# A sample mixer kernel: the inverse transform in full fp32 with z as weight, and the order of the fill

**Profile.** One profiled execution on the slowest core, in us unless ns is written; L12 is line 12 of the kernel. 1 busy time (PEld: TensorE's weight loads), 2 busy tenths in 40 slices (PEclk: granted clock), 3 DMA queues, 4 the chain that ended last, 5 costly groups with the idle time before them and its releaser, 6 DMA issues.

```text
span 201.4 us, 4217 instructions
## 1 busy us (share of the span) xinstructions
PE 184.9 (92%) x1444; PEld 178.3 (89%) x1444; DVE 167.5 (83%) x389; ACT 115.7 (57%) x261; POOL 111.4 (55%) x119
## 2 busy tenths in 40 slices
PE   5799888886999999999999999999999996999990
PEld 5587677785999999999999999999999986998990
DVE  0649989998799789997999799979999799557853
ACT  2467474667056973599257925795459734861800
POOL 1178939999381756367455737283718344741211
PEclk9999999999999999999999999999999999999998
DMA  3994012000110005000500023000300030010101
GB/s 122 288 419 177 0 32 77 0 5 0 54 50 3 0 7 156 0 3 0 146 14 2 2 68 92 0 3 1 104 5 0 2 107 0 0 52 3 54 0 52
DMA packets 7130, 10.56 MB, mean 52 GB/s; under 512 B 707, under 2 KB 5062, under 8 KB 6854
## 3 DMA queue, kind: packets, MB, share of 16 engines
q1 hardware_dynamic: 7110, 10.31, 15.5%
HBM read 8.21 MB, written 2.10 MB: 51 GB/s over the span
## 4 chain that ended last, share of the span: by engine, by line
PE 66%; DVE 12%; POOL 8%; issue 6%; DMA 2%; ACT 2%; SPq 1%; POOLq 0%; DVEq 0%; ACTq 0%
PE bank L300 15%; PE bank L304 8%; PE bank L453 7%; PE bank L454 6%; PE bank L457 6%; PE bank L502 5%; PE bank L503 5%; PE bank L511 5%; POOL w_lo L1064 3%; POOL h_lo L1051 2%; DMA ssm<-ssmT_in 2%; DVE acc L762 2%; PE bank L445 1%; PE bank L425 1%; DVE MG L811 1%
## 5 line engine op out<-in xcount | busy, mean ns | idle before, releaser
L1058 POOL TENSOR_TENSOR rstd<-var_eps,mhalf 128x2 f32<-128x2 f32 x15 | 11.0, 735 | 54.9 <-DVE var_eps L861 54.9
L1051 POOL TENSOR_TENSOR h_lo<-h_f,h_hi 128x512 fp32r<-128x512 f32 x28 | 36.5, 1317 | 5.3 <-ACT h_hi L656 5.3
L654 ACT ACTIVATE h_f<-bank,cols 128x256 f32<-128x256 f32 x64 | 30.6, 485 | 9.2 <-PE bank L457 9.0
L453 PE MATMUL bank<-x1T_hi,w_hi 128*128 128x256 f32 x128 | 33.1, 284 | 1.9 <-DVE r L896 1.7
L454 PE MATMUL bank<-x1T_hi,w_lo 128*128 128x256 f32 x128 | 32.9, 282 | 0.0
L502 PE MATMUL bank<-w_hi,h_hi 128*128 128x256 f32 x128 | 31.9, 287 | 0.0
L503 PE MATMUL bank<-w_lo,h_hi 128*128 128x256 f32 x128 | 31.3, 282 | 0.0
L762 DVE SCALAR_TENSOR_TENSOR acc<-bank,cols,acc 128x255 f32<-128x255 f32 (+1 forms) x64 | 26.5, 472 | 1.6 <-ACT acc L603 1.6
L656 ACT ACTIVATE h_hi<-bank,cols 128x256 fp32r<-128x256 f32 x56 | 27.6, 493 | 0.0
L453 PEld LDWEIGHTS bank<-x1T_hi,w_hi 128*128 128x128 f32 x128 | 24.1, 188 | 2.3 <-issue 1.8
L457 PE MATMUL bank<-x1T_lo,w_hi 128*128 128x256 f32 x128 | 24.3, 281 | 0.0
(11 more groups left out here) (125 smaller groups left out, 502.8 us busy)
## 6 DMA issues: line engine op xcount, KB each, us to landing
x_f<-u_in SPq DMA_DIRECT2D x8, 256.0 KB, 3.0
w_f<-w_in SPq DMA_DIRECT2D x2, 1024.0 KB, 7.9
u_f<-uT_in SPq DMA_DIRECT2D x7, 256.0 KB, 3.3
out<-r SPq DMA_DIRECT2D x7, 256.0 KB, 3.3
wqkv_f<-wqkvT_in SPq DMA_DIRECT2D x3, 256.0 KB, 4.5
tables<-tables_in SPq DMA_DIRECT2D x1, 320.0 KB, 4.8
ssm<-ssmT_in SPq DMA_DIRECT2D x1, 256.0 KB
h_f<-uT_in SPq DMA_DIRECT2D x1, 256.0 KB, 5.5
```

The lines of the kernel that those rows point to most:

```text
L453: pe.matmul(HID[g][:, j, :], w1_hi[:, fs[k]], x1T_hi[:, k, :], start=k == 0, stop=False)
L654: last = act.activation(h_f[:, g, j, :], HID[g][:, j, :], ACT.Gelu_apprx_tanh, bias=bias)
L1051: pool.tensor_tensor(h_lo[:, 2 * g:2 * g + 2, :], h_f[:, g, :, :], h_hi[:, 2 * g:2 * g + 2, :], ALU.subtract).then_inc(h_lo_done, 1)
```

**Starting point.**

| what | value |
|---|---|
| median of 3 runs | 205.3 us (204.7 to 209.11) |
| the profiled execution | 203.87 us, its span 201.4 us |
| TensorE busy | 184.9 us (92%), 1444 records |
| VectorE busy | 167.5 us (83%) |
| ScalarE busy | 115.7 us (57%) |
| GpSimd busy | 111.4 us (55%) |
| mean granted TensorE clock | 0.996 of full speed |

**Reference program.**

```python
q, k, v = u @ Wq.T + bq, u @ Wk.T + bk, u @ Wv.T + bv      # then channels x positions
q = dwconv(q, convq_w, convq_b); k = dwconv(k, convk_w, convk_b)   # 3 taps, causal
kv = k * v
y = irfft(rfft(kv, n=2*L) * rfft(ssm_kernel, n=2*L), n=2*L)[..., :L]
y = (y + kv * D_skip) * q
x1 = layernorm(u + y.T @ Wo.T + bo)
h  = gelu(x1 @ w1 + b1)                    # 256 -> 1024, every position is selected
out = layernorm(x1 + (h @ w2 + b2) * sigmoid(x1 @ router_weight + router_bias))
```

**Change tried.**

- The inverse transform of every sample is made in plain fp32, with z as the weight (stationary) and the table as the moving factor. It gives the transposed form (channels x positions) at once, in bank 3. The splits of z, the copy of Y and its transposes are gone, and only half of the tables is split.
- Columns 0 and 1 of the convolved q and k are computed from PSUM by VectorE in operations of their own, in place of a correction afterwards.
- In the fill ScalarE and GpSimd split the weights in another order: some w2 and wo parts come earlier, GpSimd waits for z before some, and VectorE's first shifted tap comes ahead of both z sums.
- `project(2, which=(0,))` runs ahead of `forward32(1)`. The last two samples use another set of banks for the hidden values and no longer wait for r2 ahead of the first.
- The first loads are issued ahead of the counter increments of the sync block, and eight warm-up matmuls in place of six run on a tile of their own, which VectorE clears first.

```diff
--- before.py
+++ after.py
...
@@ -129,11 +126,11 @@
         u1_f = h_f[:, 3, :, :]
         kvT_f = h_f[:, 2, :, :]
         X = [bank[0], bank[1]]
-        Y = bank[2]
         YT = ATT = X1T = bank[3]
         KPS, QPS = bank[5], bank[6]
         VPS = KVT = bank[4]
         HID = [bank[7], bank[0], bank[1], bank[5]]
+        HID_LAST = [bank[5], bank[0], bank[1], bank[6]]
         FFN = [bank[7], bank[2]]
         FILT = [bank[7], bank[3]]
 
...
@@ -188,8 +184,12 @@
 
 
         started = [(u_hi_done, FILL), (u_lo_done, FILL), (kvT_lo_done, FILL),
-                   (z_hi_done, 2), (z_lo_done, 2), (y2_hi_done, 1), (y2_lo_done, 1), (r2_ready, 2), (score_ready, 2), (h_lo_done, NG), (ffn_ready, 2), (gate_ready, 1), (tanh_done, 1),
+                   (y2_hi_done, 1), (y2_lo_done, 1), (r2_ready, 2), (score_ready, 2), (h_lo_done, NG), (ffn_ready, 2), (gate_ready, 1), (tanh_done, 1),
                    (shift_done[1], 1), (out_ready, 2), (stored, 16)]
+
+        def hid(s, g):
+
+            return (HID if s < S - 2 else HID_LAST)[g]
 
         def after(eng, s, n):
 
@@ -234,8 +234,6 @@
 
         @block.sync
         def _(sp):
-            for done, one in started:
-                sp.sem_inc(done, one)
             sp.dma_start(u_f[:, :, :], uT[0]).then_inc(ld_u, 16)
             sp.dma_start(wqkv_f[:, 0, :], wqkvT[:, 0, :]).then_inc(ld_wqkv[0], 16)
             sp.dma_start(cols[:, :], cols_in).then_inc(ld_cols, 16)
@@ -245,6 +243,8 @@
             sp.dma_start(ssm[:, :, :], ssmT).then_inc(ld_ssm, 16)
             sp.dma_start(wqkv_f[:, 2, :], wqkvT[:, 2, :]).then_inc(ld_wqkv[2], 16)
             sp.dma_start(u1_f, uT[1]).then_inc(ld_u1, 16)
+            for done, one in started:
+                sp.sem_inc(done, one)
 
             def load_u(s):
                 sp.wait_ge(u_hi_done, s)
@@ -307,7 +307,7 @@
             def keep_warm(bank, count):
 
                 for _ in range(count):
-                    pe.matmul(bank[:, 0, 0:P], sel_f[:, :], sel_f[:, :], start=True, stop=True)
+                    pe.matmul(bank[:, 0, 0:P], warm[:, :], warm[:, :], start=True, stop=True)
 
             def tab(n):
                 return tab_hi[:, n * P:(n + 1) * P], tab_lo[:, n * P:(n + 1) * P]
@@ -369,18 +369,21 @@
                         last = pe.matmul(X[b][:, n, :], tables[:, n * P:(n + 1) * P], kvT_f[:, b, :], start=True, stop=True)
                     last.then_inc(X_ready, 1)
 
-            def inverse32(s):
-
+            def inverse(s):
+
+                if s == 0:
+                    pe.wait_ge(filt_set, 1)
                 pe.wait_ge(z_ready, 2 * s + 2)
-                for b in range(NT):
-                    for n in range(2):
-                        last = pe.matmul(Y[:, b, :], tables[:, (2 + n) * P:(3 + n) * P], z[:, n, b, :], start=n == 0, stop=n == 1)
+                for e in range(KD):
+                    for b in range(NT):
+                        for n in range(2):
+                            last = pe.matmul(YT[:, e, b * P:(b + 1) * P], z[:, n, b, e * P:(e + 1) * P],
+                                             tables[:, (2 + n) * P:(3 + n) * P], start=n == 0, stop=n == 1)
                 last.then_inc(y_ready, 1)
 
             def attention_out32(s):
 
                 pe.wait_ge(ld_wo, 16)
-                pe.wait_ge(filt_set, 1)
                 pe.wait_ge(y2_ready, s + 1)
                 for t in range(NT):
                     for e in range(KD):
@@ -398,32 +401,15 @@
             def forward(s):
 
                 pe.wait_ge(kvT_hi_done, s + 1)
+                if s == FILL:
+                    pe.wait_ge(tab_hi_done, 1)
+                    pe.wait_ge(tab_lo_done, 1)
                 after(pe, mul_done, 2 * s)
                 for b in range(NT):
                     for n in range(2):
                         last = product(X[b][:, n, :], [(*tab(n), kvT_hi[:, b, :], kvT_lo[:, b, :])],
                                        late=(kvT_lo_done, s + 1) if b == n == 0 else None)
                     last.then_inc(X_ready, 1)
-
-            def inverse(s):
-
-                pe.wait_ge(z_hi_done, 2 * s + 2)
-                if s == 1:
-                    pe.wait_ge(tab_hi_done, 1)
-                    pe.wait_ge(tab_lo_done, 1)
-                after(pe, y_kept, s)
-                after(pe, r2_ready, 2 * s)
-                for b in range(NT):
-                    last = product(Y[:, b, :], [(*tab(2 + n), z_hi[:, n, b, :], z_lo[:, n, b, :]) for n in range(2)],
-                                   late=(z_lo_done, 2 * s + 2) if b == 0 else None)
-                last.then_inc(y_ready, 1)
-
-            def transpose_y(s):
-                pe.wait_ge(y_kept, s + 1)
-                for e in range(KD):
-                    for b in range(NT):
-                        last = pe.transpose(YT[:, e, b * P:(b + 1) * P], y[:, b, e * P:(e + 1) * P], ident)
-                last.then_inc(yT_ready, 1)
 
             def attention_out(s):
...
@@ -445,26 +431,28 @@
                         last = pe.transpose(X1T[:, k, t * P:(t + 1) * P], x1[s % 2][:, t, k * P:(k + 1) * P], ident)
                 last.then_inc(x1T_ready, 1)
 
-            def hidden(g, j, hi=True, lo=True):
+            def hidden(s, g, j, hi=True, lo=True):
 
                 fs = [slice(k * DFF + (2 * g + j) * P, k * DFF + (2 * g + j + 1) * P) for k in range(KD)]
                 if hi:
                     for k in range(KD):
-                        pe.matmul(HID[g][:, j, :], w1_hi[:, fs[k]], x1T_hi[:, k, :], start=k == 0, stop=False)
-                        pe.matmul(HID[g][:, j, :], w1_lo[:, fs[k]], x1T_hi[:, k, :], start=False, stop=False)
+                        pe.matmul(hid(s, g)[:, j, :], w1_hi[:, fs[k]], x1T_hi[:, k, :], start=k == 0, stop=False)
+                        pe.matmul(hid(s, g)[:, j, :], w1_lo[:, fs[k]], x1T_hi[:, k, :], start=False, stop=False)
                 if lo:
                     for k in range(KD):
-                        last = pe.matmul(HID[g][:, j, :], w1_hi[:, fs[k]], x1T_lo[:, k, :], start=False, stop=k == KD - 1)
+                        last = pe.matmul(hid(s, g)[:, j, :], w1_hi[:, fs[k]], x1T_lo[:, k, :], start=False, stop=k == KD - 1)
                     return last
 
             def hidden_bank(s, g, mid, front):
                 if s == 0:
                     pe.wait_ge(w1_hi_done, g + 1)
                     pe.wait_ge(w1_lo_done, g + 1)
-                if g == 0:
+                if g == 0 and front:
                     pe.wait_ge(r2_ready, 2 * s + 1)
                 elif g == 3 and front:
                     pe.wait_ge(conv_step[0], 4 * (s + 2) + 4)
+                elif g == 3 and mid:
+                    pe.wait_ge(conv_step[1], 4 * S)
                 elif g in (1, 2) and mid:
                     pe.wait_ge(mul_done, 2 * (s + 1) + 2)
 
@@ -473,17 +461,17 @@
                 pe.wait_ge(x1T_hi_done, s + 1)
                 for g in range(2):
                     hidden_bank(s, g, mid, front)
-                    hidden(g, 0, lo=False)
+                    hidden(s, g, 0, lo=False)
                 pe.wait_ge(x1T_lo_done, s + 1)
                 for g in range(2):
-                    hidden(g, 0, hi=False)
-                    hidden(g, 1).then_inc(hid_ready, 1)
+                    hidden(s, g, 0, hi=False)
+                    hidden(s, g, 1).then_inc(hid_ready, 1)
 
             def ffn_up(s, mid, front, pairs):
                 for g in pairs:
                     hidden_bank(s, g, mid, front)
-                    hidden(g, 0)
-                    hidden(g, 1).then_inc(hid_ready, 1)
+                    hidden(s, g, 0)
+                    hidden(s, g, 1).then_inc(hid_ready, 1)
 
             def ffn_down_hi(s, t, mid, pairs=range(NG)):
 
@@ -492,8 +480,6 @@
                 pe.wait_ge(b2_set, 1)
                 pe.wait_ge(sel_set, 1)
                 pe.wait_ge(r2_ready, 2 * s + t + 1)
-                if t == 1 and mid:
-                    pe.wait_ge(y_kept, s + 2)
                 ts = slice(t * P, (t + 1) * P)
                 for f in range(2 * pairs[0], 2 * pairs[-1] + 2):
                     if f % 2 == 0:
@@ -513,10 +499,14 @@
                 pe.matmul(FFN[t][:, 0, :], sel[:, :], b2_hi[:, :], start=False, stop=True).then_inc(ffn_ready, 1)
 
             def body(i, mid=True, front=True, load=True, first=False):
-                if front:
+                if first:
+                    project(i + 2, which=(1,))
+                elif front:
                     project(i + 2, which=(0,))
                 transpose_x1(i)
-                if front:
+                if first:
+                    project(i + 2, which=(2,))
+                elif front:
                     project(i + 2, which=(1, 2))
                 else:
                     keep_warm(KVT, 2)
@@ -524,7 +514,6 @@
                     ffn_up_first(i, mid, front)
                     inverse(i + 1)
                     ffn_up(i, mid, front, pairs=range(2, NG))
```

(145 more changed lines are left out.)

**After the run.** The edit saved 3.6% of the run time.

The changed kernel takes 197.37 us (median of 5 runs, 196.69 to 198.31), against 204.93 us before: a ratio of 0.9635, 95% interval 0.9588 to 0.9682. It is faster by 3.7%.

A forecast was written before the change was run, and what follows sets the result against it. TensorE was taken to set the time from 58 us, GpSimd to bound the fill before. 205.3 - 0.5 (steady samples) - 4 (fill with start) - 2.5 (end) = 198.3 us, range 195.8 to 201.3 us.

The forecast's parts named there:

- the steady samples: In each sample's inverse, 1.8 us in place of 1.8 to 1.9 us: about -0.1 us a sample, -0.5 us together.
- the fill: Before 58 us, bound by GpSimd: weight splits moved into its idle gap, h_lo earlier; with the start, -4 us.
- the end: End of the kernel: most of TensorE's waits, 1.7 us for r2 and 1.6 us for z_lo, removed: -2.5 us.
- This cap: In the fill, VectorE, busy 5.00 of 5 us from 35 to 40 us, lets through about 3.2 of some 5 us.
- The start: Start of the kernel: first load moved ahead of the counter increments, about -0.8 us, counted within the fill's -4 us.
- The strongest way to the other side: Each inverse: fp32 records with fresh weights at 0.24 us, 2 us more, about 212 us; slower by over 2%: 0.03.

**Why the prediction was right in its sum, and where its terms were wrong.**

The prediction was 198.3 us (195.8 to 201.3), the sum of -0.5 us in the steady samples, -4 us in the fill and -2.5 us at the end. 197.37 us was measured. The total, the direction and the place of the main gain were right; all three terms had wrong sizes, one a wrong sign, and their errors nearly cancel. That the total came within 1 us is in good part luck.

**The main cause** is the fill: TensorE no longer stops in the stretch from the transposes of x1(0) to those of x1(1), which went from 25.73 to 20.38 us, 5.35 of the 6.7 us by which the span fell. 1.4 us of it is one projection moved ahead of the mark; most of the rest is the waits for GpSimd's h_lo, the low part of the hidden values (1.7 us), and one for z_lo, the low part of z, which the new inverse doesn't need (1.6 us). The order in which GpSimd and ScalarE split the weights weighs most: with that order alone put back, the changed kernel took 203.93 us, a ratio of 0.9938 to the kernel before in place of 0.9635. That run took back the order, the waits for z and ScalarE's halves together, so it doesn't say which of these weighs how much, and about 2 us of its rise of 6.6 us is clock, by the estimate below. No run added the new order alone to the kernel before.

**The fill was put at -4 us and is -6.5 us** (-1.1 us to x1(0), -5.35 us behind it). The mechanism was as forecast: GpSimd's idle 3.38 us ahead of its first work on x1 are filled with the low parts of weights (0.18 us are left), and h_lo starts 6.7 us earlier, where some 5 us had been expected. Three things were missed in the size:
- TensorE's wait of 1.6 us for z_lo was counted with the end. On the timeline it ends at 40.90 us, in the fill: the waits view gives totals over the whole span, and no time of the wait had been looked up. With the old inverse put back alone (199.06 us) that wait came back at the same 1.6 us, and the fill lost 2.8 us.
- Of the 5 us that h_lo could come earlier only 3.2 us were let through, because VectorE was busy 5.00 of 5 us from 35 to 40 us in the kernel before. This cap was not there: most of that busy time was VectorE held up beside GpSimd. A sum for z took 1.78 us at 35.70 us, beside GpSimd's splits, and 0.68 us in the changed kernel, where GpSimd waits for z; with GpSimd's old order put back it took 1.78 us again. The two z_lo took 3.45 us at 37.40 us and 1.30 us a sample later. An estimate from these rows: 1.10 us and 2.15 us, some 3 us of the time from 35 to 41 us.
- A TensorE that stops can lose its clock as well. With the old order of splits the granted clock fell to 0.50, the lower of the two levels (1.2 GHz), behind the waits for h_lo, from 48 to 54 us, and TensorE issued 12 records in 2 us in place of 19. An estimate from these rows: 7 of 19 records less over the some 5 us in which it was busy, about 2 us on top of the waits. The Trainium skill, in "TensorE: Matmul & The Clock Gate", section "HAM oscillation — how this bites in real kernels", describes a kernel in which each wait for a load between two groups of matmuls lets the clock fall back, so that the next group starts cold. The trace agrees in kind, with 0.50 at 50 to 54 us, but behind four shorter waits with matmuls between them, the longest 1.2 us. The profiled executions of before and after both stay at the upper level there, so their difference of 6.7 us holds none of this.

**The steady samples were put at -0.1 us each and are +0.19 us** (21.55 to 21.74 us), so +0.75 us over four where a gain had been forecast. The price of the work was right: the old inverse and its four transposes took 1.45 and 0.44 us, 1.89 us in all, and the sixteen records of the new one 1.79 us, where 1.8 us had been read from four warm-up records late in the kernel. What failed is the step from a sum of durations to a period: it put the pauses at nothing. The four transposes of y stood between the last hidden values and their use, and gave ScalarE 0.44 us for the last gelu. Without them TensorE pauses 0.09 us for it and 0.17 us for h_lo. That is 0.26 us of pauses against 0.10 us of saved work, +0.16 us by the rows where +0.19 us was measured. A run with only the inverse moved behind these hidden values, so that it stands where the transposes had stood, brought the period to 21.45 us with the same sixteen records. That is the gain of 0.1 us that had been forecast. The pauses are the cause.

**The end was put at -2.5 us and is -1.0 us**: -1.5 us between x1(6) and x1(7), +0.5 us in the sample before. The wait of 1.7 us for r2, which VectorE makes from the bank that the hidden values need, was read rightly: with the old banks put back alone, the stretch went from 16.67 to 18.09 us. The rest of the forecast was the wait for z_lo, which isn't there. The +0.5 us has the same pauses as a steady sample, and a longer wait for x1(6) (0.67 us in place of 0.30 us). It too hangs on where the inverse stands: with the inverse moved behind the hidden values that wait was gone and the stretch took 20.19 us, 0.4 us less than before the change. By what path the place of the inverse delays x1(6) was not followed. From x1(1) to x1(6) the later place gives 2.1 us in all (105.97 us in place of 108.08 us), which the change as made leaves unused.

**The start was put at -0.8 us, from earlier loads and with no row of the trace named, and is -1.1 us, but not for the reason given alone.** With only the earlier loads and the new warm-up, x1(0) came at 35.81 us, 3.35 us later than before. GpSimd's first operations had also moved forward, on top of VectorE's correction of the edge columns, which took 3.36 us in place of 0.15 us. With the edge columns computed from PSUM added to it, x1(0) came at 31.45 us. The prediction had counted these edge operations as nothing; they are what makes the earlier start safe.

**The strongest way to the other side** was that fp32 records with fresh z weights take 0.24 us each, 2 us more an inverse and about 212 us in all. It did not come about. The twelve warm-up records it was read from ran at the very start of the kernel; sixteen such records of the changed kernel take 3.78 us there, and the sixteen of an inverse 1.79 us. The row that was nearest in state, four records late in the kernel, was the right one to price with.

**What to carry to other kernels.**

- A wait in a table of totals needs its time before it enters a sum by stretches: one row of the timeline would have moved 1.6 us from the end to the fill.
- Where a reorder fills an engine's idle gap, follow what that engine does next up to the one that waits for it. And where TensorE is the limit, work taken from between two dependent groups should be replaced by other work: here the inverse itself, put in that place, took away the pauses.
- An early start can be a loss. Check what each earlier operation now runs beside, above all small VectorE operations with both inputs in SBUF beside a GpSimd stream. A VectorE that is busy all the time may be held up for most of it; compare each record with the same operation elsewhere in the trace.

**What the runs showed of the hardware.**

- A VectorE `tensor_tensor` of 128 x 4 elements with both inputs in SBUF took 3.36 us beside GpSimd's 128 x 512 and 128 x 256 operations and 0.15 us just ahead of them. It ended 0.03 us after the last of several GpSimd operations that followed each other without a gap, and not after the one under way when it began. The form with one input in PSUM (128 x 2 elements) showed 0.34 us for two, at 23.78 us in the changed kernel, in the middle of GpSimd's w_lo operations from 22.53 to 25.03 us. The Trainium skill, "SBUF — State Buffer", section "Who interferes with whom", states that a VectorE instruction with two SBUF inputs contends with a GpSimd instruction that reads SBUF, and one with at most one SBUF input, outside the two-port modes, does not; of the two-port modes it says that the one that issues first has the shared ports for its whole instruction and the other is blocked. The trace agrees in kind; VectorE was blocked here for longer than one GpSimd instruction.
- Both engines pay for it. A 128 x 512 sum of two SBUF tiles on VectorE took 1.78 us beside GpSimd and 0.68 us without. GpSimd's four w2 splits took 6.35 us in the kernel before, where VectorE made z and z_lo beside them, and 5.05 us in the changed kernel (2.50, 1.27 and 1.28 us).
- An fp32 matmul of 128 columns is two records 0.11 us apart at the upper clock level (1.79 us for sixteen), also with a fresh weight each, and an fp32r matmul of 256 columns is one record each 0.12 us. Behind fp32 records, the second fp32r record comes 0.20 to 0.21 us after the first in place of 0.12 us. This is no loss: the first comes as much earlier (1.70 us behind the start of the sixteen, where the first of four fp32 transposes comes 1.79 us behind it).
- The fill reached x1(1) with or without a stretch at half clock, behind a wait of 2.0 us for x1(0) each time. The changed kernel's profiled execution had 1.00 there and took 20.38 us from x1(0) to x1(1). The run with the old banks, whose fill is the same, had 0.60 and 0.54 from 32 to 36 us and took 21.90 us; the run with the inverse later had 0.50 and 0.74 there and took 21.63 us. What decides between them is open.
